# Half-array attention scores, stored copies of the split parts, and first normalisations on another engine

**Trace summary.** One profiled execution on the slowest core, in us unless ns is written; L12 is line 12 of the kernel. 1 busy time (PEld: TensorE's weight loads), 2 busy tenths in 40 slices (PEclk: granted clock), 3 DMA queues, 4 the chain that ended last, 5 costly groups with the idle time before them and its releaser, 6 DMA issues.

```text
span 526.9 us, 14330 instructions
## 1 busy us (share of the span) xinstructions
PE 468.9 (89%) x4121; PEld 330.4 (63%) x4121; DVE 416.6 (79%) x1519; ACT 358.0 (68%) x782; POOL 286.2 (54%) x579
## 2 busy tenths in 40 slices
PE   3898999999999999999999999989787789999981
PEld 1644646656545555555565556459677689998971
DVE  6888888998998999899898898875656555557865
ACT  7476777767767876876877858875546457776750
POOL 5513454454666766666667665725555555545532
PEclk9859999999999999999999999999999899999997
DMA  7324233133233233233233325812122222225553
GB/s 226 127 85 132 70 101 105 52 105 100 71 110 114 73 102 115 79 100 111 85 99 117 92 81 172 232 46 64 52 71 78 82 67 74 70 83 176 178 171 101
DMA packets 49453, 54.92 MB, mean 104 GB/s; under 512 B 6563, under 2 KB 41553, under 8 KB 49376
## 3 DMA queue, kind: packets, MB, share of 16 engines
q1 hardware_dynamic: 44736, 45.18, 29.6%
q0 software_dynamic: 4320, 8.47, 4.8%
q10 hardware_dynamic: 320, 0.36, 0.2%
HBM read 34.96 MB, written 17.90 MB: 100 GB/s over the span
## 4 chain that ended last, share of the span: by engine, by line
PE 54%; DVE 26%; ACT 6%; issue 6%; another core or an unknown queue 4%; DMA 3%; POOL 1%; ACTq 1%; POOLq 0%; SPq 0%; DVEq 0%
PE psO L1046 11%; DVE psS L1360 9%; PE psS L1009 8%; PE psT L1208 7%; DVE maxs L1363 6%; PE psM L1219 5%; PE psO L1219 5%; PE psT L1022 4%; PE psS L1208 2%; ACT PT L822 2%; PE psS L1198 2%; PE psS L1012 1%; DVE xn L1289 1%; DVE maxs L1360 1%
## 5 line engine op out<-in xcount | busy, mean ns | idle before, releaser
L822 ACT ACTIVATE PT<-psT 128x512 f32<-128x512 f32 x320 | 172.4, 597 | 70.7 <-PE psO L1046 45.8
L1360 DVE CUSTOM_DVE_ANT_0 psS<-mask_row,psS 128x512 f32<-128x512 bf16 (+1 forms) x232 | 142.8, 624 | 27.5 <-PE psS L1009 27.3
L1009 PE MATMUL psS<-Ks,Qs 96*128 96x128 bf16 (+3 forms) x512 | 134.2, 310 | 11.4 <-DVE maxs L1363 6.4
L598 POOL TENSOR_SCALAR_AFFINE_SELECT PT<-PT 128x512 f32<-128x512 f32 x124 | 76.7, 633 | 70.2 <-ACT PT L822 68.4
L706 POOL DMA_INDIRECT token_y<-Qs,y_row x71 | 70.9, 998 | 75.9 <-DVE Qs L1761 41.8
L1022 PE MATMUL psT<-Qs,Ks 108*128 108x384 bf16 (+3 forms) x512 | 109.0, 299 | 2.8 <-ACT PT L822 2.1
L1009 PEld LDWEIGHTS psS<-Ks,Qs 96*128 96x128 bf16 x512 | 50.6, 99 | 56.3 <-DVE maxs L1363 25.4
L629 POOL DMA_INDIRECT sorted_x<-xn,place x64 | 63.2, 987 | 30.8 <-issue 11.3
L1363 DVE TENSOR_REDUCE maxs<-psS 128x2 f32<-128x512 f32 (+3 forms) x120 | 76.2, 671 | 3.3 <-PE psS L1012 2.6
L1046 PE MATMUL psO<-PT,Vs 128*32 128x512 f32 (+3 forms) x1024 | 75.8, 436 | 0.5 <-ACT PT L822 0.5
L1022 PEld LDWEIGHTS psT<-Qs,Ks 108*128 108x128 bf16 x512 | 44.0, 97 | 30.0 <-ACT PT L822 9.9
(11 more groups left out here) (260 smaller groups left out, 749.8 us busy)
## 6 DMA issues: line engine op xcount, KB each, us to landing
Qs<-q_parts SPq DMA_DIRECT2D x96, 96.0 KB
Ks<-k_parts SPq DMA_DIRECT2D x95, 96.0 KB
xs_t<-sorted_x SPq DMA_DIRECT2D x71, 65.0 KB
w_sb<-in_L_ffn_w SPq DMA_DIRECT2D x16, 256.0 KB
k_parts<-kparts SPq DMA_DIRECT2D x8, 384.0 KB, 3.2
q_parts<-qparts SPq DMA_DIRECT2D x8, 384.0 KB, 3.4
x_all<-in_L_attn_x SPq DMA_DIRECT2D x8, 256.0 KB, 4.9
v_all<-token_y SPq DMA_DIRECT2D x4, 512.0 KB
```

Source lines behind the costliest of these rows:

```text
L598: pool.affine_select(out=square, in_=square, compare_op=ALU.is_ge, fill=0.0, base=0, pattern=[[0, GH], [1, P]], channel_multiplier=-1).the ...
L822: act.activation(PT[:, n * T:(n + 1) * T], psT[:, bank, :], ACT.Exp).then_inc(prob_done[bank], 1)
L1009: last = pe.matmul(psS[:, bank, c0:c0 + n], Qs[0:QK_ROWS, g, h, j * P:n], Ks[0:QK_ROWS, g, h, 0:n], start=True, stop=alone)
L1360: dve.tensor_tensor_reduce(src, mask_row[:, (CH - 1 - j) * P:], src, 1.0, NEG, ALU.add, ALU.max, maxs[:, par, j, h:h + 1]).then_inc(scores ...
```

**Starting point.**

| what | before |
|---|---|
| median time of three runs | 508.55 us |
| time of the profiled execution (its span) | 526.9 us |
| TensorE busy | 468.9 us (89%), 4121 matmuls |
| TensorE weight loads | 330.4 us (63%) |
| VectorE busy | 416.6 us (79%) |
| ScalarE busy | 358.0 us (68%) |
| GpSimd busy | 286.2 us (54%) |
| DMA queue of the loads and stores | 44736 packets, 45.18 MB, 29.6% of 16 engines |
| chain that ended last | TensorE 54%, VectorE 26%, ScalarE 6%, issue 6%, DMA 3% |

**Computes.**

```python
# attention, HD = 8
q = (x @ Wq).reshape(b, t, H, HD); k = (x @ Wk).reshape(b, t, H, HD); v = (x @ Wv).reshape(b, t, H, HD)
s = jnp.einsum('bqhd,bkhd->bhqk', q * HD ** -0.5, k)
s = jnp.where(causal[None, None], s, -jnp.inf)
p = jax.nn.softmax(s, axis=-1)
o = jnp.einsum('bhqk,bkhd->bqhd', p, v).reshape(b, t, H * HD)
x = x + o @ Wo + bo
# experts
probs = softmax(layernorm(x) @ gate_w.T); topk_probs, topk_idx = top_k(probs, 2)
x = x + sum over the two of topk_probs * (relu(xn @ w1[e] + b1[e]) @ w2[e] + b2[e])
```

**Change tried.** The score products of a head take 56 rows (seven products of parts times 8 features) and not 96 (nine products, and a block of zeros). With three rows for the maximum that makes 59. Two heads of a group lie in rows 0 to 63, the other two in rows 64 to 127, so every score matmul reads one half of the rows, and the order of the heads in the tasks alternates between the halves. The first row block of scores, one task of four heads, becomes two tasks of two heads. The parts are stored in DRAM once for each product in which they occur, in row order, so that a half is loaded as one run of rows; the loads are two for each of q and k and not three. All rows of the k tile are set to -1 once, where before rows were cleared and a selection of -1 was written. GpSimd does the first normalisation for batches 2 to 7, before it was VectorE. The row numbers of the scatter are reduced straight into integers, without a separate cast.

```diff
 STEPS = BATCH * GROUPS
 PARTS = 3
 
-PART_ROWS = (0, 64, 32)
-QK_ROWS = 96
-SHIFT0 = 96
+HALVES, HH = 2, GH // 2
+HALF = P // HALVES
+Q_PART = (0, 0, 0, 1, 1, 1, 2)
+K_PART = (0, 1, 2, 0, 1, 2, 0)
+PRODUCTS = len(Q_PART)
+QK_ROWS = PRODUCTS * HD
+ST_ROWS = QK_ROWS + PARTS
 SHIFTS = PARTS * GH
-ST_ROWS = SHIFT0 + SHIFTS
 VW = 32
 SCALE = float(HD) ** -0.5
 EPS = 1e-5
...
 RING = 3
+TURNS = (0, 2, 1, 3)
 SCORE_TASKS = (
-    [[(3, h, 0)] for h in range(GH)]
-    + [[(2, h, 0)] for h in range(GH)]
-    + [[(0, h, h * P) for h in range(GH)]]
-    + [[(1, h, 0), (1, h + 1, 2 * P)] for h in range(0, GH, 2)]
+    [[(3, h, 0)] for h in TURNS]
+    + [[(2, h, 0)] for h in TURNS]
+    + [[(0, h, 0), (0, h + 1, P)] for h in range(0, GH, HH)]
+    + [[(1, h, 0), (1, h + 1, 2 * P)] for h in range(0, GH, HH)]
 )
 NSCORE = len(SCORE_TASKS)
...
 PROB_TASKS = (
-    [[(0, h, 0)] for h in range(GH)]
-    + [[(1, h, 0), (3, h, 3 * P)] for h in range(GH)]
-    + [[(2, h, 0), (2, h + 1, 2 * P)] for h in range(0, GH, 2)]
+    [[(0, h, 0)] for h in TURNS]
+    + [[(1, h, 0), (3, h, 3 * P)] for h in TURNS]
+    + [[(2, h, 0), (2, h + 1, 2 * P)] for h in range(0, GH, HH)]
 )
 NPROB = len(PROB_TASKS)
...
+        Qs = sb("Qs", [P, GROUPS, HH, T], BF16)
+        Ks = sb("Ks", [P, GROUPS, HH, T], BF16)
         Vs = sb("Vs", [P, GROUPS, CH, GH, VW])
         PT = sb("PT", [P, PT_COLS])
...
-        q_dram = nc.dram_tensor("q_parts", [BATCH, PARTS, GROUPS, HD * GH, T], BF16, kind="Internal").ap()
-        k_dram = nc.dram_tensor("k_parts", [BATCH, PARTS, GROUPS, HD * GH, T], BF16, kind="Internal").ap()
+        q_dram = nc.dram_tensor("q_parts", [BATCH, PRODUCTS, GROUPS * HALVES, HD * HH, T], BF16, kind="Internal").ap()
+        k_dram = nc.dram_tensor("k_parts", [BATCH, PRODUCTS, GROUPS * HALVES, HD * HH, T], BF16, kind="Internal").ap()
...
-        QK_LOADS = 2 * PARTS * 16
-        Q_STORES, K_STORES = 16, 16
+        QK_LOADS = 2 * HALVES * 16
+        SHIFT_LOADS = HALVES * 16
+        Q_STORES, K_STORES = PARTS * 16, PARTS * 16
         TURNED = E + E * FC + 2 * P
 
-        def rows_of(dst, g, a):
-
-            return dst[PART_ROWS[a]:PART_ROWS[a] + HD * PARTS, g, :, :].rearrange("r h t -> r (h t)")
-
-        def load_k(eng, b, g, parts=range(PARTS)):
-
-            for a in parts:
-                eng.dma_start(rows_of(Ks, g, a), k_dram[b, a, g].rearrange("(d h) t -> d (h t)", h=GH).unsqueeze(1)
-                              .to_broadcast([HD, PARTS, GH * T])).then_inc(qk_loaded[g], 16)
+        def rows_of(dst, g, half, rows=QK_ROWS):
+
+            return dst[half * HALF:half * HALF + rows, g, :, :].rearrange("r h t -> r (h t)")
+
+        def load_k(eng, b, g, halves=range(HALVES)):
+
+            for half in halves:
+                eng.dma_start(rows_of(Ks, g, half), k_dram[b, :, g * HALVES + half].rearrange("n (d h) t -> n d (h t)", h=HH))\
+                    .then_inc(qk_loaded[g], 16)
 
         def load_q(eng, b, g):
 
-            for a in range(PARTS):
-                eng.dma_start(rows_of(Qs, g, a), q_dram[b, :, g].rearrange("i (d h) t -> d i (h t)", h=GH)).then_inc(qk_loaded[g], 16)
+            for half in range(HALVES):
+                eng.dma_start(rows_of(Qs, g, half), q_dram[b, :, g * HALVES + half].rearrange("n (d h) t -> n d (h t)", h=HH))\
+                    .then_inc(qk_loaded[g], 16)
+
+        def store_parts(eng, dram, parts, part_of, b, stored):
+
+            for i in range(PARTS):
+                places = [n for n in range(PRODUCTS) if part_of[n] == i]
+                first, apart = places[0], places[1] - places[0] if len(places) > 1 else 1
+                eng.dma_start(dram[b, first:places[-1] + 1:apart].rearrange("n c r t -> (c r) n t"),
+                              parts[:, b % 2, i, :].unsqueeze(1).to_broadcast([P, len(places), T])).then_inc(stored[b % 2], 16)
...
                 sp.wait_ge(qsplit_done, b + 1)
-                sp.dma_start(q_dram[b].rearrange("i g r t -> (g r) i t"), qparts[:, u, :, :]).then_inc(q_stored[u], 16)
+                store_parts(sp, q_dram, qparts, Q_PART, b, q_stored)
 
             def store_k(b):
                 u = b % 2
                 sp.wait_ge(ksplit_done, b + 1)
-                sp.dma_start(k_dram[b].rearrange("i g r t -> (g r) i t"), kparts[:, u, :, :]).then_inc(k_stored[u], 16)
+                store_parts(sp, k_dram, kparts, K_PART, b, k_stored)
 
             def load_shift(s, g):
                 sp.wait_ge(shiftT_copied, s + 1)
-                sp.dma_start(Qs[SHIFT0:SHIFT0 + SHIFTS, g, :, :],
-                             shiftT[:, g % 2, :].unsqueeze(1).to_broadcast([SHIFTS, GH, T])).then_inc(shift_loaded[g], 16)
+                for half in range(HALVES):
+                    r0, r = half * HALF + QK_ROWS, half * PARTS * HH
+                    sp.dma_start(Qs[r0:r0 + PARTS, g, :, :], shiftT[r:r + PARTS * HH, g % 2, :]).then_inc(shift_loaded[g], 16)
 
             store_k(0)
             store_q(0)
-            sp.wait_ge(rows_cleared, 2 * GROUPS)
...
             pool.memset(identf[:, :], 0.0).then_inc(const_step, 1)
...
             pool.memset(center[:, :], -1.0 / D).then_inc(const_step, 1)
...
-                pool.affine_select(out=own[:, :], in_=own[:, :], compare_op=ALU.not_equal, fill=-1.0,
-                                   base=-(SHIFT0 + i * GH), pattern=[[-1, GH]], channel_multiplier=1)\
-                    .then_inc(const_step, 1)
-                pool.wait_ge(const_step, 6 + i)
-
-
...
+            def first_norm(b):
+
+                at_least(pool, xT_ready, b - 1)
+                pool.wait_ge(mean_done, 1)
+                own_wait()
+                for c in range(CH):
+                    t = b * CH + c
+                    last = pool.tensor_scalar(xn[:, b % 2, c, :], x_all[:, t, :], mean[:, t:t + 1], rstd[:, t:t + 1],
+                                              ALU.subtract, ALU.mult)
+                last.then_inc(xn_ready, 1)
 
             def score_x(b):
...
                     score_x(b + AHEAD_QKV)
+                if g == 3 and b + 1 + AHEAD_QKV < BATCH:
+                    first_norm(b + 1 + AHEAD_QKV)
                 if last and g == 3:
                     scatter(b - 1, 0)
...
             split_shift(1, 1)
+            first_norm(AHEAD_QKV)
...
-            def own_rows(g):
-
-                act.activation(Ks[96:128, g, :, :], own[96:128, :].unsqueeze(2).to_broadcast([32, GH, T]), ACT.Copy)\
-                    .then_inc(slots_set, 1)
-
-            def clear_rows(dst, g):
-
-                rows = dst[0:QK_ROWS, g, :, :].rearrange("p h t -> p (h t)").bitcast(F32)
-                act.activation(rows, zeros[0:QK_ROWS, 0:1].to_broadcast([QK_ROWS, GH * T // 2]), ACT.Copy).then_inc(rows_cleared, 1)
+            def set_rows(g):
+
+                rows = Ks[:, g, :, :].rearrange("p h t -> p (h t)")
+                act.activation(rows, zeros[:, 0:1].to_broadcast([P, HH * T]), ACT.Copy, bias=-1.0).then_inc(rows_set, 1)
...
             act.activation(no_root[:, :], zeros[:, 0:1], ACT.Sqrt)
-            for g in range(GROUPS - 1):
-                clear_rows(Qs, g)
+            for g in range(GROUPS):
+                set_rows(g)
             root(0, CH, 1)
-            clear_rows(Qs, GROUPS - 1)
-            for g in range(GROUPS // 2):
-                clear_rows(Ks, g)
             copy_xn(0, xT_bank[0])
             root(CH, 2 * CH, 2)
-            for g in range(GROUPS // 2, GROUPS):
-                clear_rows(Ks, g)
             first_k(0, k_bank[0])
             second_k(0)
...
-            act.wait_ge(const_step, 8)
-            for g in range(GROUPS):
-                own_rows(g)
...
                     alone = len(SCORE_TASKS[a]) == 1 and s >= PE_MASKED
-                    last = pe.matmul(psS[:, bank, c0:c0 + n], Qs[0:QK_ROWS, g, h, j * P:n], Ks[0:QK_ROWS, g, h, 0:n],
-                                     start=True, stop=alone)
+                    r0 = h // HH * HALF
+                    last = pe.matmul(psS[:, bank, c0:c0 + n], Qs[r0:r0 + QK_ROWS, g, h % HH, j * P:n],
+                                     Ks[r0:r0 + QK_ROWS, g, h % HH, 0:n], start=True, stop=alone)
                     if not alone:
...
-                    last = pe.matmul(psT[:, bank, c0:c0 + T - i * P], Ks[0:ST_ROWS, g, h, i * P:(i + 1) * P],
-                                     Qs[0:ST_ROWS, g, h, i * P:T], start=True, stop=s < STEPS - 1)
+                    r0 = h // HH * HALF
+                    last = pe.matmul(psT[:, bank, c0:c0 + T - i * P], Ks[r0:r0 + ST_ROWS, g, h % HH, i * P:(i + 1) * P],
+                                     Qs[r0:r0 + ST_ROWS, g, h % HH, i * P:T], start=True, stop=s < STEPS - 1)
                     if s == STEPS - 1:
...
                 if g == 0 and not first:
                     turn_attention(b - 1, psM)
...
                     count_rows(b - 1, psO)
-                sc(9)
+                sc(10)
...
                     turn_shift(0, 0, 0)
-                if a == 5:
```

(102 more changed lines are left out.)

**Estimate beforehand.** The prediction took TensorE and VectorE, both nearly full in the attention stage, as the joint bound. Relief of both would save 0.4 to 0.5 us a step, about 13 us over some 30 steps: 496 us, range 484 to 511.

**Outcome.** Change in run time: +10.3%.

The changed kernel takes 566.56 us (median of 6 runs, 556.9 to 569.28), the kernel before beside it 508.39 us (6 runs), 58 us less. Four of the six fell in a slower state, over 1.5% above the shortest, so the ratio is taken from the two others (556.9 and 564.31 us, median 560.6): 1.1028, 95% interval 1.0951 to 1.1106, or 52 us. The forecast was 496 us with a range to 511. The changed kernel's runs spread with TensorE's clock: the shortest, 556.9 us, has a mean granted clock of 0.915 and the longest, 569.28 us, one of 0.895. The profile after is of the shortest run.

The account below looks back on a forecast made before the run.

Parts of the forecast that it names:

- the sum: Attention steps: 1 us less TensorE and net 0.5 us less VectorE work, giving 0.4 to 0.5 us less a step.
- the strongest way to slower: Full-row masks between half-array scores: 16 array emptyings a step at some 0.15 us, 2.4 us, about 518 us; slower 0.20.
- Two neighbours in different halves can overlap: Score matmuls on TensorE: perfect pairing would save 2.1 us a step; perhaps half, 1 us, was expected.
- VectorE at about 8.6 us a step sets the pace: Attention step: with both engines relieved, VectorE, down net 0.5 us from about 9.1, would bound the step.
- relief of both engines pays 0.4 to 0.5 us a step: Attention step of 10.0 us: only relieving TensorE and VectorE together shortens it, about 13 us over some 30 steps.
- GpSimd has room for the normalisations: Attention stage: GpSimd, busy 37.5 of 60 us, can take the normalisations, relieving VectorE of 0.42 us a step.
- count as even: At the start: fewer rows cleared against first stores writing over twice the bytes, taken to cancel.

**Why the prediction was wrong.**

The main cause of the loss is the mask matmuls left on all 128 rows between half-array score matmuls: each makes the array change shape and back. With the masks read from the same half as their scores, and all else of the change in place, the kernel (which then leaves out half of the mask in the row maxima) took 530.1 us, where the changed kernel took 560.6 in its two shortest runs and 566.6 by the median of all six: 30 to 36 us less, of 52 to 58. The mirror shows the same: the kernel before with its mask matmuls cut to 64 rows, and nothing else, took 554.0 us beside 509.4, 45 us more. In both traces a 128-column score matmul and the mask beside it, 0.06 us apart without the change of shape, are 0.16 us apart. Second comes TensorE's clock on half rows, about 25 us.

Point by point:

- The failed step: the sum put the change of shape at nothing. It stood beside the sum only, as the strongest way to slower, at 0.15 us for each of 16 changes and 518 us in all, with 0.20 for any slower outcome, and no row spoke for or against it. The traces show 0.10 us a change at full clock and 0.11 at half clock (128-column neighbours 0.22 us apart after, 0.11 before), 1.6 us of TensorE's time a step. A step grew by less: by 0.73 us in the 15 steps that the changed kernel and the one with half-row masks both ran at full clock (10.74 and 10.01), and by 0.98 us in the mirror (10.76 and 9.78, 27 steps). The rest of the loss came by steps with a stretch at half clock. So the price of one change was set too high, but 518 us was too low even by the prediction's own terms: 2.4 us more and 1 us less make 10.8 us of TensorE in a step that had 10.0, some 25 us in 31 steps. The Trainium skill ("TensorEngine Tiling (Array Packing)", Key Properties) says "Mode switching requires drain". The step from 0.06 to 0.16 us agrees with it; the trace shows the time and not the drain itself.
- "Two neighbours in different halves can overlap": right. They start 0.01 us apart. With the heads ordered so that neighbours share a half, the kernel with half-row masks took 543.4 us and not 530.1, so pairing gave 13.3 us, 0.4 us a step where 1 was predicted. At full clock it gave less, 0.15 us a step (9.97 and 10.12 us, in 11 steps that both ran so); the rest lies in the steps with a stretch at half clock, of which there were 13 with pairs and 17 without. The Trainium skill ("TensorEngine Tiling (Array Packing)", Key Properties) says that different tiles can execute in parallel; the trace agrees, with that 0.01 us.
- A term that was missing altogether: the clock. The prediction took full clock for granted. The mean granted clock fell from 0.974 to 0.915 (profiles), which with two levels is 2 x (1 - clock) x span, about 27 us at 1.2 GHz before and 95 us after. At the start alone the level rose at 39 us before and at 64 us after, with TensorE busy for 40.9 of the 41 us ahead of that. The kernel of half rows, half-row masks and no pairs took 543.4 us; the same kernel with these matmuls on all rows took 518.0 us, at a mean clock of 0.983 and not 0.904. In the 14 steps that both ran at full clock the full-row kernel is no faster (10.11 and 10.00 us), and all of the gain lies in the 17 others, so these 25 us are the clock. Why half rows lose it is open. The changes of shape are not enough of a reason in mid-stage: the kernel before with masks on 64 rows, 16 changes a step, kept 0.98 from 100 to 280 us. That leaves the fewer rows themselves, the time that TensorE spent idle (1.1 us of a full-clock step on half rows, 0.7 on all) and the values, which were not the same; none was tried alone. At the start the changes of shape do go with a lower clock: that kernel had 0.78 from 40 to 100 us, and its first two steps took 29.2 us and not 16.4. The Trainium skill ("TensorE: Matmul & The Clock Gate", Part 1) says that the default is the throttled state and that activity releases it; here TensorE was busy by the records for 41 us and stayed at half clock, so being busy in that sense was not enough.
- "VectorE at about 8.6 us a step sets the pace", and relief of both engines pays 0.4 to 0.5 us a step: wrong. With normalisation, cast and task split changed on full rows, VectorE had 10 us less work in 180 us, about what was forecast, and the kernel took 514.1 us beside 509.4. Its waiting for scores grew from 14.2 to 22.2 us in that window. Relief of TensorE did shorten a step. Over the same 18 steps, all at full clock, the mean is 10.02 us in the kernel before, 10.22 with these other parts on full rows, 10.20 with the new layout too and these matmuls on all 128 rows, and 9.97 with half rows, half-row masks and pairs. So the other parts cost 0.2 us a step, half arrays gave 0.24 back, and what is left of the forecast 0.4 to 0.5 is 0.06. Which of the other parts costs the 0.2 us wasn't tried.
- "GpSimd has room for the normalisations": they fit, at 0.79 us each where VectorE needed 0.34 at best. In the changed kernel, putting them back on VectorE gave 578.9 us, 12 to 18 us more. The loss lies in one step of each batch, in which two of the four now run (about 17.2 us at a mean clock of 0.70, where it was 11.2 at full clock); the other steps hardly changed. On full rows the parts together with this move gave no gain. Whether the longer step lowers the clock or the clock makes it longer is left open.
- Stores of over twice the bytes "count as even": not isolated. Full-row products with the new layout, loads, stores and order took 518.0 us, the other parts alone 514.1, so all of that is about 4 us. The first copy of the maxima starts at 37.2 us with half-row masks and at 34.1 with the other parts alone, so part of it may lie ahead of the steps.

The path from the kernel before to the changed one, by kernels that differ in one group of things each: other parts +5, layout and stores +4, half rows +25, pairing -13, mask matmuls that change the shape +30 (+36 by the median of all six runs). These are differences along one path, so they add up to the whole loss by construction; by another path a term can have another size, as the masks' 45 us in the kernel before show.

**What to carry to other kernels.**

Here splitting the array did not pay even with every mask in the shape of its neighbours (530.1 us beside 508.1), and with masks of another shape it lost 30 us more. Before splitting, list what stands between the split matmuls, and count each change there and back at about 0.1 us of TensorE's time. Look at the granted clock of every version, since half rows cost more by it here (25 us) than pairing returned (13 us). When two engines are both over 90% busy, test the relief of each alone before building on it. And compare steps of the same place and clock: steps of this kernel differ by over 1 us with their place in the batch, so a mean over whichever steps ran at full clock compares different work.

**What the runs showed of the hardware that was not expected.**

- A change between 128-row and 64-row matmuls costs 0.10 us at full clock and 0.11 at half clock (start to start of 128-column neighbours 0.16 and not 0.06 us, 0.22 and not 0.11). It also comes between 96 and 64 rows.
- The same sequence of matmuls on half of the rows was at half clock for about 104 us of 541 (mean clock 0.904), on all rows for about 18 us of 517 (0.983).
- Matmuls in different halves of the rows start 0.01 us apart. Ordering the heads for it gave 0.15 us a step at full clock and 13.3 us in all.
- TensorE was busy by the records for 40.9 of 41 us, from 23 to 64 us of the changed kernel, and its granted clock stayed at 0.50.
- The runs of the changed kernel differ by 12 us, from 556.9 us at clock 0.915 to 569.28 us at 0.895; those of the kernel before beside it by 2 us.
